# A routed feed-forward kernel: the first load on two queues, paced weight copies, a new order of four steps, one shift later

### What is the reference?

```python
x = L0_attn_x
x = _layernorm(x + _L0_attn_ref(x, gamma, beta, Wqkv, Wout))   # residual + attention @ Wout inside
logits = x @ router_w
assignments = argmax(logits);  weights = softmax(logits)[assignments]
hid = gelu(x @ w1[expert] + b1[expert])        # 128 -> 256
moe_out = (hid @ w2[expert] + b2[expert]) * weights
x = _layernorm(x + moe_out)
```

### Which lines change?

Four edits, and two small ones.

1. The first chunk of x is loaded in two halves, two tiles on SP's queue and two on ScalarE's, ahead of the qkv weights there. The chunk's semaphore is waited for at 32 in place of 16 (`X_PARTS`). The router's load goes behind the small vectors; on TensorE the router's product goes behind two of the bias products, the turn of the output weights behind the third, and four of 34 fillers go.
2. Weight copy j from step 6 on waits on SP until ScalarE has copied tile j - 6, for the last eight copies tile 15.
3. `output(11)` to `output(14)` follow right behind the next step's layer 1, each ahead of the layer 1 after that. ScalarE's copies of tiles 14 and 15 move one step back. `hidden` no longer waits for `hid_ok`; the `output` in front of it in TensorE's order waits for the same value.
4. The shift of group 5 goes behind step 25.

The small ones: the constants in `eps_k` are 128 wide and are read four times over in place of 512 wide.

```diff
--- before.py
+++ after.py
@@ -47,7 +47,7 @@
 GROUPS = [(0, 1), (1, 2), (2, 4), (4, 6), (6, 8), (8, 11), (11, 14), (14, 16)]
 POWERS = 6
 POWER_BEFORE = {0: 1, 1: 2, 3: 3, 4: 4, 6: 5}
-SHIFT_AFTER = {15: 1, 17: 2, 20: 3, 22: 4, 24: 5}
+SHIFT_AFTER = {15: 1, 17: 2, 20: 3, 22: 4, 25: 5}
 APPLY_AFTER = {16: [1], 18: [2], 19: [3], 21: [4], 22: [5], 23: [6], 24: [7], 25: [8], 26: [9], 27: [10],
                28: [11, 12, 13, 14, 15]}
 MAGIC = float(0x5F3759DF)
@@ -57,6 +57,8 @@
 X1_ACT = [4, 6, 9, 12]
 X1_POOL = [0, 2, 3, 4]
 LATE = 11
+W1_FIRST = 6
+X_PARTS = [2, 1, 1, 1]
 KNOWN = "count() gives the number of experts that begin at or before a step, at most E - 1"
 
 
@@ -120,7 +122,7 @@
         wo_sb = sb("wo_sb", [P, D])
         wo_t = sb("wo_t", [P, D])
         rw_sb = sb("rw_sb", [P, E])
-        eps_k = sb("eps_k", [P, C * P], BF16)
+        eps_k = sb("eps_k", [P, P], BF16)
         blocks = sb("blocks", [P, H, HD])
         nothing = sb("nothing", [P, 240], BF16)
         vec_rows = sb("vec_rows", [E * FC + 2, P])
@@ -318,21 +320,21 @@
             return nc.s_assert_within(j - e[j], max(0, j - (E - 1)), min(j, NT - 1),
                                       skip_runtime_bounds_check_because=KNOWN)
 
+        def load_x(engine, c, tiles):
+            b, h = c // CB, c % CB
+            src = x[b].rearrange("(p j) d -> p j d", j=JB)[:, C * h + tiles[0]:C * h + tiles[-1] + 1, :]
+            engine.dma_start(x_sb[:, C * c + tiles[0]:C * c + tiles[-1] + 1, :], src).then_inc(x_in[c], 16)
+
         @block.sync
         def _(sp):
-            def load_x(c):
-                b, h = c // CB, c % CB
-                src = x[b].rearrange("(p j) d -> p j d", j=JB)[:, C * h:C * h + C, :]
-                sp.dma_start(x_sb[:, C * c:C * c + C, :], src).then_inc(x_in[c], 16)
-
-            load_x(0)
-            load_x(1)
-            load_x(2)
-            load_x(3)
+            load_x(sp, 0, range(0, C // 2))
+            load_x(sp, 1, range(C))
+            load_x(sp, 2, range(C))
+            load_x(sp, 3, range(C))
             sp.dma_start(wo_sb[:], wout).then_inc(wout_in, 16)
 
             for c in range(NC):
-                sp.wait_ge(x_in[c], 16)
+                sp.wait_ge(x_in[c], X_PARTS[c] * 16)
             sp.wait_ge(wqkv_in, 16)
             sp.wait_ge(rw_in, 16)
             sp.dma_start(w1_sb[:, :, 0:F], w1.rearrange("e d f -> d e f")).then_inc(w1_in, 16)
@@ -353,6 +355,8 @@
                 sp.dma_start(dst, rows[:, C * c:C * c + C, :]).then_inc(x1_out, 16)
 
             def load_w1(j):
+                if j >= W1_FIRST:
+                    sp.wait_ge(px_ok, min(j - W1_FIRST + 1, NT))
                 sp.dma_start(w1_cur[:, j, :],
                              w1_sb[:, bass.ds(e[j], 1), :].rearrange("p a n -> p (a n)")).then_inc(w1_cur_in[load_of(j)], 16)
 
@@ -550,11 +554,12 @@
 
         @block.scalar
         def _(act):
+            load_x(act, 0, range(C // 2, C))
             act.dma_start(wqkv_sb[:], wqkv).then_inc(wqkv_in, 16)
-            act.dma_start(rw_sb[:], router_w).then_inc(rw_in, 16)
             act.dma_start(vec_rows[E * FC:E * FC + 1, :], gamma.rearrange("(a d) -> a d", a=1)).then_inc(vec_in, 16)
             act.dma_start(vec_rows[E * FC + 1:E * FC + 2, :], beta.rearrange("(a d) -> a d", a=1)).then_inc(vec_in, 16)
             act.dma_start(vec_rows[0:E * FC, :], b1.rearrange("e (c f) -> (e c) f", c=FC)).then_inc(vec_in, 16)
+            act.dma_start(rw_sb[:], router_w).then_inc(rw_in, 16)
             act.dma_start(b2_rows[:], b2).then_inc(b2_in, 16)
 
             def vectors():
@@ -728,10 +733,10 @@
             for j in range(NP):
                 if j + 1 < NP:
                     gelu(j + 1, (j + 1) % U)
-                if j < LATE + 1:
+                if j < LATE:
                     tile_t(j + 3)
-                elif j == LATE + 2:
-                    tile_t(LATE + 4)
+                elif j in (LATE + 1, LATE + 2):
+                    tile_t(j + 2)
                 for t in APPLY_AFTER.get(j, ()):
                     apply(t)
 
@@ -794,7 +799,7 @@
 
             def stats1(c):
 
-                dve.wait_ge(x_in[c], 16)
+                dve.wait_ge(x_in[c], X_PARTS[c] * 16)
                 ts = range(C * c, C * c + C)
                 for t in ts:
                     last = dve.bn_stats(stats[:, t, :], x_sb[:, t, :])
@@ -1150,7 +1155,8 @@
                     pe.wait_ge(xt_ok, NC)
                 else:
                     pe.wait_ge(qs_ok, c - 1)
-                mm(r_of(c), ones[:], eps_k[:], True, False)
+                mm(r_of(c).rearrange("p (i n) -> p i n", n=P), ones[:], eps_k[:].unsqueeze(1).to_broadcast([P, C, P]), True,
+                   False)
 
             def den(c):
                 pe.wait_ge(ks_ok, c // CB + 1)
@@ -1216,16 +1222,16 @@
             idle_k = ps_k[:, 2, 0:240]
             idle_r = ps_r[:, 0:240]
             pe.wait_ge(filler_ok, 2)
-            keep_busy(idle_k, 34)
+            keep_busy(idle_k, 30)
             pe.wait_ge(pool_c, P_IDENT)
             pe.wait_ge(vec_in, 48)
             pe.transpose(ps_vec, vec_rows[:], ident[0:E * FC + 2, 0:E * FC + 2]).then_inc(vec_ps, 1)
-            router_centre()
             key_biases()
             query_biases()
-            weights_turn()
+            router_centre()
             tr_x(0)
             value_biases()
+            weights_turn()
             proj_q(0)
             tr_x(1)
             proj_k(0)
@@ -1282,8 +1288,6 @@
             def hidden(j):
                 pe.wait_ge(px_ok, min(j, NT - 1) + 1)
                 pe.wait_ge(w1_cur_in[load_of(j)], 16 if j < ALONE else 32)
-                if j >= 2:
-                    pe.wait_ge(hid_ok, 2 * j - 2)
                 tile = xs_t[:, bass.ds(tile_of(j, e), 1), :].rearrange("p a n -> p (a n)")
                 for c in range(FC):
                     last = mm(ps_h[j % 2][:, c, :], w1_cur[:, j, c * P:(c + 1) * P], tile)
@@ -1312,15 +1316,15 @@
                 turn(j + 3)
                 output(j)
             hidden(LATE + 1)
+            output(LATE)
+            hidden(LATE + 2)
             turn(LATE + 3)
-            hidden(LATE + 2)
-            output(LATE)
             output(LATE + 1)
             hidden(LATE + 3)
+            output(LATE + 2)
             turn(LATE + 4)
-            output(LATE + 2)
+            output(LATE + 3)
             hidden(LATE + 4)
-            output(LATE + 3)
             for j in range(LATE + 4, NP):
                 if j + 1 < NP:
                     hidden(j + 1)
```

### What did one profiled run look like?

The page is one execution under the profiler, slowest core; times in us unless marked ns, Lnnn a source line. Parts: engine busy times, 40 slices in busy tenths (PEclk is TensorE's granted clock), DMA queues, the critical chain, the costliest instruction groups (busy, mean ns, idle before and its releaser), DMA issues.

```text
span 104.4 us, 2202 instructions
## 1 busy us (share of the span) xinstructions
PE 77.7 (74%) x592; PEld 67.1 (64%) x594; DVE 65.8 (63%) x270; ACT 59.9 (57%) x186; POOL 64.0 (61%) x109
## 2 busy tenths in 40 slices
PE   5987999999999698073868599799899999600000
PEld 3765869998887695043557499699798989400000
DVE  4699995746759789881105336535788876878500
ACT  0416697767288999990137447746457695822200
POOL 6758799840005378908767747730286898777670
PEclk9999999999999999975599999999999999995555
DMA  1937999700000001453887788840000101011110
GB/s 38 341 134 227 366 322 291 206 8 3 0 0 9 0 0 51 152 203 92 258 254 224 210 271 230 226 125 2 0 0 25 60 25 50 25 50 53 50 50 25
DMA packets 9674, 12.16 MB, mean 117 GB/s; under 512 B 1426, under 2 KB 7230, under 8 KB 9662
## 3 DMA queue, kind: packets, MB, share of 16 engines
q1 hardware_dynamic: 8276, 9.69, 28.3%
q0 software_dynamic: 1024, 2.11, 8.2%
q10 hardware_dynamic: 362, 0.23, 1.0%
HBM read 6.07 MB, written 2.11 MB: 78 GB/s over the span
## 4 chain that ended last, share of the span: by engine, by line
PE 31%; DVE 23%; DMA 12%; POOL 11%; ACT 10%; issue 9%; POOLq 1%; DVEq 1%
DMA acc<-x_rows,source 8%; PE ps_a L1050 6%; PE ps_o L1050 6%; POOL out L540 6%; PE ps_q L1050 5%; PE ps_k L1050 4%; PE ps_r L1050 4%; DMA x_sb<-L_attn_x 4%; DVE acc L1000 3%; ACT rows L636 3%; POOL rstd L393 3%; DVE st L1032 2%; ACT rows L648 2%; POOL acc L521 2%; PE ps_t L1060 2%
## 5 line engine op out<-in xcount | busy, mean ns | idle before, releaser
L521 POOL DMA_INDIRECT acc<-x_rows,source x16 | 16.2, 1014 | 8.3 <-issue 3.7
L1000 DVE SCALAR_TENSOR_TENSOR acc<-ps_o,share,acc 128x128 f32 x29 | 10.2, 351 | 15.5 <-PE ps_o L1050 8.4
L1050 PE MATMUL ps_o<-w_sb,hid 128*128 x116 | 18.7, 284 | 1.2 <-ACT hid L715 1.0
L540 POOL DMA_INDIRECT out<-k_parts,source x16 | 15.9, 997 | 4.6 <-issue 3.7
L393 POOL TENSOR_TENSOR rstd<-ve,exponent 128x4 f32<-128x4 f32 (+3 forms) x14 | 12.5, 896 | 9.2 <-DVE ve L1038 6.7
L1050 PEld LDWEIGHTS ps_o<-w_sb,hid 128*128 128x128 f32 x116 | 15.2, 191 | 2.2 <-issue 2.0
L715 ACT ACTIVATE hid<-ps_q,shared 128x128 f32<-128x128 f32 x30 | 9.3, 362 | 5.6 <-PE ps_q L1050 5.6
L720 ACT ACTIVATE k_parts<-acc,shift,rstd 128x128 f32<-128x128 f32 x15 | 7.0, 488 | 8.8 <-DVE shift L1022 8.8
L715 ACT ACTIVATE hid<-ps_k,shared 128x128 f32<-128x128 f32 x28 | 8.7, 363 | 5.4 <-PE ps_k L1050 4.3
L1050 PE MATMUL ps_q<-xs_t,shared 128*128 (+1 forms) x60 | 10.5, 298 | 0.4 <-ACT xs_t L710 0.4
L1050 PE MATMUL ps_k<-xs_t,shared 128*128 x56 | 9.7, 295 | 1.3 <-ACT xs_t L710 1.3
(11 more groups left out here) (210 smaller groups left out, 193.1 us busy)
## 6 DMA issues: line engine op xcount, KB each, us to landing
shared<-w_sb SPq DMA_DIRECT2D x29, 129.0 KB, 2.4
w_sb<-L_ffn_w SPq DMA_DIRECT2D x1, 1792.0 KB, 7.7
x_rows<-rows SPq DMA_DIRECT2D x4, 258.0 KB, 2.1
x_sb<-L_attn_x SPq DMA_DIRECT2D x4, 256.0 KB, 4.2
acc<-x_rows,source POOLq DMA_INDIRECT x16, 3.3
out<-k_parts,source POOLq DMA_INDIRECT x16
wqkv_sb<-L_attn_Wqkv ACTq DMA_DIRECT2D x1, 192.0 KB, 3.9
wo_sb<-L_attn_Wout SPq DMA_DIRECT2D x1, 64.0 KB, 4.7
```

The source lines that it names most:

```text
L521: pool.indirect_dma_start(acc[:, t, :], None, x1_rows, bass.IndirectOffsetOnAxis(ap=source[:, t:t + 1], axis=0), bounds_check=last_token, ...
L540: pool.indirect_dma_start(out_rows, bass.IndirectOffsetOnAxis(ap=source[:, t:t + 1], axis=0), res[:, t, :], None, bounds_check=last_token, ...
L1000: dve.scalar_tensor_tensor(out=tile, in0=ps_y[j % 2], scalar=share[:].rearrange("p t e -> p (t e)")[:, bass.ds(t_of[j] * ROW + j, 1)], in1 ...
L1050: return pe.matmul(o, l, r, start=start, stop=stop)
```

### What were the times without the change?

| | |
|---|---|
| median of three runs | 106.53 us (105.52 to 107.42) |
| profiled execution, time | 106.11 us |
| profiled execution, span | 104.4 us |
| busy: TensorE, VectorE, ScalarE, GpSimd | 77.7, 65.8, 59.9, 64.0 us |

### What was predicted before the run?

The end was set by late gathers, VectorE's adds, then GpSimd. Pacing 1.4, layer 2 order -0.2, shift 0.3 and start 0.2 sum to 1.7: 106.11 becomes 104.4, plus half of 0.42 gives 104.6 us, range 103.5 to 106.0.

### What happened to the run time?

The edit saved 1.1% of the run time.

The changed kernel takes 105.12 us (median of 4 runs, 104.74 to 105.52), beside 106.31 (4 runs, 105.52 to 107.42) for the kernel before: a ratio of 0.9886, 95% interval 0.984 to 0.9933. Timed once more it gave 0.988 [0.983, 0.9931], median 104.68. So it gains about 1.2%: both intervals exclude no change, but the gain is less than the two per cent that the prediction names. Ratios leave out executions more than 1.5% above a kernel's fastest; medians count all.

The account below looks back on a forecast made before the run.

Parts of the forecast that it names:

- the DMA share: Sign of being right: DMA share near 0.55 in the stretch of the gathers, where it was 79% from 52 to 60 us.
- VectorE without the 0.78: Sign in the tail: VectorE no longer waits 0.78 us for GpSimd's root before the shift of group 5.
- a turn of tile 13 near 67.5: Sign at the loop's last turn on TensorE: tile 13 turned near 67.5 us instead of 69.08.
- From the root of group 2 on GpSimd is rigid: From 79.00 us GpSimd runs with only issue gaps until one wait at 99.18, so finishing tile 3 earlier moves the end equally.
- The shift: Tail, shift of group 5 one step back: GpSimd's wait for ScalarE before store 14 goes, gaining 0.3 us at most.
- The start: First chunk of x split over two queues, qkv weights following: gains 0.2 us, bounds 0 and 0.35.
- the branch that was said not to move: Start: TensorE waits for the vectors' DMA until 7.09, ScalarE works to 8.81; this unmoved branch caps the gain at 0.35.
- The rival of a falling clock: Fewer fillers idle TensorE, the clock halves ahead of 7.09 us, losing 1.7 to 3.3 us: 107.1 us; chance 0.05.
- Pacing: Weight copies wait for tiles, gathers land on time: gather 13 leaves at 64.36, gain 1.4 us, bounds 0.8 and 1.9.
- the rival of the late gathers: Late gathers are not the copies' doing; gather 13 leaves at 65.27, gain 0.5 instead of 1.4: 105.7 us; chance 0.22.
- The copies were never late: Rival: paced copies held past their step by the px_ok wait eat the gain, time stays at 106; chance 0.03.
- The order of layer 2: Steps 11 to 14: add 13 comes 0.2 later against the turn of tile 13; costs 0.2 us, bounds 0 and 0.35.

Follow-up runs that it names:

- three more gathers: Changed kernel plus three gathers of rows of x into an unread tile in GpSimd's idle time near 21 us; ratio to the kernel before 0.9897.
- after again: The changed kernel, no edit, timed and profiled a second time; ratio to the kernel before 0.988, profiled execution 105.00 us.
- order undone: Changed kernel with the old order of layer 2, ScalarE's copies of tiles 14 and 15 and waits ahead of layer 1 put back; ratio 0.9878.
- pacing alone: Kernel before with only the waits on weight copies from copy 6 on added, run twice; ratios 1.0047 and 0.9857, medians 106.59 and 106.21 us.
- six copies: Changed kernel without weight copies 6 to 28, later steps reusing copies 0 to 5 (wrong result); ratio to the kernel before 0.9791, 103.82 us.
- free gathers: Changed kernel without GpSimd's wait for ScalarE's copy of tile t - 4 ahead of gather t; ratio to the kernel before 0.9824, median 104.20 us.
- tile 14 ahead: Changed kernel with tile 14's turn ahead of layer 2 of step 11 and its copy ahead of step 13's activation; ratio 0.9848, median 104.77 us.

### Why was the prediction right, and where it was not?

The forecast of 104.6 held (105.12, range 103.5 to 106.0), and the end is set where it said. One step is wrong in size, and one rival is half true. Of the signs named beforehand, the DMA share, the landing times, GpSimd's stores without a gap and VectorE without the 0.78 came; gathers with no wait for ScalarE and a turn of tile 13 near 67.5 did not, in the execution profiled.

*From the root of group 2 on GpSimd is rigid.* Right, and better than claimed: 27.05 to 27.11 us with the old place of the shift, 26.76 to 26.81 with the new one, whatever came before. (In the kernel with three more gathers the span ends 4.2 us behind the start of the last store instead of 3.9.) **The shift** is worth 0.3 us, as costed.

*The start.* Costed at 0.2, bounds 0 and 0.35; 0.28 in the profile after. Over the ten profiles with the new start the first gather lies at 46.30 to 46.98 us, over the four with the old one at 46.78 to 46.95. It varies because the branch that was said not to move now binds alone: the first projection follows the vectors' matmul by 2.48 us in after and after again (7.05 to 9.53, 6.83 to 9.31), and by 2.49 in the order undone (7.34 to 9.83), where nothing is won. The rule that splitting a load over two queues saves only issue time (the Trainium skill, "DMA: Bandwidth & Descriptors", "Rules for kernel authors") does not describe this part: the first chunk came 0.92 earlier. But that the qkv weights no longer run beside it is part of the same edit, so the split alone is not shown. The rival of a falling clock is refuted by the 1.00 from 4.5 to 14 us.

*Pacing.* The mechanism is shown: DMA share 0.79 to 0.51, median landing 3.3 to 2.8, the gain lost when it is undone. The size of 1.4 is the term that varies: first gather to turn of 13 takes 22.24 and 22.09 us without pacing and 20.60 to 21.60 in the nine executions with the pacing of the change and gathers that wait for ScalarE, so 0.5 to 1.6 less, and 0.81 in the profile after. It was not only the copies: gather 6 took 4.68 us as before, and with GpSimd's wait for ScalarE it cost every tile behind it. That is the rival of the late gathers: its gather 13 (65.27) was nearer to this execution (65.11), and my 64.36 to after again (64.09) and to both executions with pacing alone. Of those nine, three have a gather 6 of 4.5 to 4.8 us; there gather 13 leaves at 65.11 to 65.44 and tile 13 is turned at 68.10 to 68.55. In the other six gather 6 takes less than 4 us; gather 13 leaves at 64.06 to 64.37 and tile 13 is turned at 67.18 to 67.70. I had treated as two cases what is a draw in each execution. The six copies show that the late places stay without any later copies, though less late, and the free gathers that GpSimd's wait is part of what a late gather costs (20.41 from the first gather to the turn). The copies were never late: in the profile after no layer 1 waits for its weights.

*The order of layer 2* is the step that failed in size. I wrote that add 13 comes 0.2 later against the turn of tile 13, bounds 0 to 0.35, and that the turn of tile 15 behind layer 1 of step 14 gives 0.1 back. By the starts of the matmuls it is 0.72 for the add (4.44 before, 73.63 - 69.19; 5.16 after, 73.26 - 68.10), or 0.61 counted from the weight load at 69.08 as in the prediction, and 0.83 for the root of group 2. The path is the one that I followed: layer 1 of step 13, its activation, the copy of tile 14, layer 1 of step 14. Its links were too short. Layer 1 of step 13 starts 1.93 behind the turn of 13 (70.03 - 68.10), where I had 1.6 (70.7 - 69.08). Of that, 0.24 is not the order's: in the profile after, the weights of layer 2 of step 10 follow the turn of 13 by 0.35 (68.45) instead of 0.11 (69.19 - 69.08), a gap that the trace puts down to issue and no run explains. Pacing alone, with the old order and the same 0.35 (67.64 to 67.99), takes 10.08 us from the turn of 13 to the root where the kernel before takes 9.81. Another 0.24, from the end of the copy (71.30 + 0.27) to layer 1 of step 14 (71.81), I had put at nothing. The turn of 14 comes late as well, 2.48 behind that of 13 instead of 1.11, but it holds nobody: the copy at 71.30 stands behind ScalarE's activation, and its row names no wait. The kernel with tile 14 ahead, which moves the turn and the copy together, gets 0.7 back. What I did not see at all is the other side: in the old order the stretch from the turn of 13 to that root takes 9.81 to 11.43 us, the long ones behind a late gather 14 or 15; in the new one 10.46 to 10.70, whatever lands when (gather 14 of 4.8 us in the kernel with three more gathers: 10.47). So by these twelve profiles the order trades 0.4 to 0.9 us in a lucky execution for safety in an unlucky one, which fits the even timings of the order undone; no experiment tests that by itself.

Taken together, the two errors go the same way: 0.6 too little cost for the order, and 0.6 too much gain from the gathers in the worse draw. So the profiled execution gained 0.59 us where the sum has 1.7. The medians gained 1.19, and that 105.12 is near the forecast is in part luck: the rival of the late gathers had 105.7, about as far off on the other side. That the gain of the medians is twice the difference of the two profiles fits the draw of the gathers, but was not measured by itself.

### What carries over to other kernels?

Where the same stage can run well or badly by luck of its transfers, one profile prices the draw and not the change: put the milestones of several executions in a table, and cost each part between two milestones. A producer that waits for a consumer's progress (GpSimd's gathers for ScalarE's copies) turns one late transfer into a delay of all that follow; if each tile has its own buffer, the wait can go, which here gave about half a per cent more (0.9824 against 0.988, with intervals that overlap) and the closest spread. And before a new order is priced, compare executions that stand alike at its start: here 0.24 us lay right behind the turn of 13 in an execution with the old order too.

### What did the runs show of the hardware?

Late gathers have their places. In nearly every profile gather 6 or 7 and one or more of 13 to 15 take 2.9 to 5.0 us, where with pacing their neighbours mostly take 2.5 to 2.8; without later copies too (3.2 and 3.7). At about the same time, once between 55 and 58 us and once between 66 and 71, an instruction transfer of some 16 KB (five carry 0.08 MB) runs on a queue of its own; the 5.8 and 9.5% of 16 engines in one microsecond above are 0.9 and 1.5 us of one engine. Whether it holds the gather up, and which engine's program asks for it, stays open: three more gathers ahead did not move it.

The granted clock comes and goes at different times in the same code. In the windows view of the changed kernel it is back at 2.4 GHz soon after 52 us; with the order undone, an edit that changes nothing before layer 1 of step 2, it stays at 1.2 GHz until after 57. First the changed kernel:

```profile
52.00:54.00 2.00, 1.17 (x7) 0.93 (x6) 0.00 (x0) 0.95 (x4) 1.08 (x2) 0.81 0.53 148
54.00:56.00 2.00, 2.00 (x18) 1.99 (x19) 0.49 (x3) 1.02 (x4) 1.70 (x2) 1.00 0.43 109
```

Then the kernel with the order undone:

```profile
52.00:54.00 2.00, 1.54 (x6) 1.14 (x6) 0.00 (x0) 0.85 (x4) 1.15 (x2) 0.50 0.49 156
54.00:56.00 2.00, 1.80 (x8) 1.81 (x9) 0.00 (x0) 0.65 (x4) 1.49 (x2) 0.50 0.40 112
56.00:58.00 2.00, 2.00 (x13) 1.94 (x12) 0.91 (x3) 0.65 (x4) 1.50 (x2) 0.60 0.65 187
```

From 50 to 52 us TensorE had been 1.64 and 1.65 us busy, at 1.2 GHz in both; from 44 to 48 the granted clock was 0.74 in the first and 0.50 in the second, so there it also fell earlier. The end hardly shows it (turn of 13 at 68.10 and 68.21), since both leave gather 13 at about the same time (65.11 and 65.27).
